# A gated cross-attention and FP4 feed-forward layer: attention by batch, full fp32 products instead of split halves, and a new order at the end

**Profile.** One profiled execution on the slowest core, in us unless ns is written; L12 is line 12 of the kernel. 1 busy time (PEld: TensorE's weight loads), 2 busy tenths in 40 slices (PEclk: granted clock), 3 DMA queues, 4 the chain that ended last, 5 costly groups with the idle time before them and its releaser, 6 DMA issues.

```text
span 125.7 us, 2102 instructions; the slowest of 8 cores (120.6 to 125.7 us)
## 1 busy us (share of the span) xinstructions
PE 101.0 (80%) x638; PEld 76.0 (60%) x638; DVE 87.4 (70%) x194; ACT 56.9 (45%) x175; POOL 74.2 (59%) x93
## 2 busy tenths in 40 slices
PE   6708999879967199979899935798999899999810
PEld 6606999745635177745777713796756566776400
DVE  0036855930888996999985842956999999888560
ACT  4020009939232349635330303436865366978520
POOL 8101957007802988999965360253579799886530
PEclk9995589999999559999657998559999999999995
DMA  1999699999999710000000000000000000000003
GB/s 27 176 258 296 230 310 333 191 258 228 170 228 210 178 48 0 0 0 5 0 0 3 0 10 5 5 0 0 3 0 5 0 0 0 0 8 0 3 5 125
DMA packets 4871, 10.43 MB, mean 83 GB/s; under 512 B 1000, under 2 KB 1256, under 8 KB 4728
## 3 DMA queue, kind: packets, MB, share of 16 engines
q1 hardware_dynamic: 4856, 10.25, 33.1%
HBM read 9.83 MB, written 0.41 MB: 82 GB/s over the span
## 4 chain that ended last, share of the span: by engine, by line
PE 23%; DVE 20%; DMA 18%; POOL 11%; SPq 11%; issue 10%; ACT 4%; DVEq 0%; ACTq 0%
DMA scale_lo<-in_down_scales 18%; PE bank L952 5%; PE bank L1073 5%; POOL part_gate L350 4%; PE bank L942 4%; DVE word_tmp L609 3%; POOL part_up L350 3%; DVE part_gate L770 3%; PE bank L919 3%; PE bank L836 2%; SPq L241 2%; POOL wdn_hi L332 2%; SPq L249 2%; DVE codes_up L607 2%; DVE codes_up L615 2%
## 5 line engine op out<-in xcount | busy, mean ns | idle before, releaser
L1073 PE MATMUL bank<-mT_hi,codes_up 128*128 128x200 f16 (+1 forms) x112 | 18.2, 243 | 4.1 <-issue 3.1
L332 POOL TENSOR_TENSOR wdn_hi<-codes_down,scale_hi 128x512 fp32r<-128x512 fp8e4 x11 | 14.1, 1280 | 8.2 <-DVE scale_lo L630 8.2
L1073 PE MATMUL bank<-mT_lo,codes_up 128*128 128x200 f16 (+1 forms) x112 | 18.0, 240 | 0.7 <-issue 0.7
L1073 PEld LDWEIGHTS bank<-mT_hi,codes_up 128*128 128x128 fp8e4 x112 | 11.1, 103 | 8.7 <-issue 6.4
L350 POOL TENSOR_TENSOR part_gate<-part_gate 128x200 f32<-128x200 f32 (+1 forms) x14 | 7.9, 567 | 11.2 <-DVE part_gate L770 11.1
L332 POOL TENSOR_TENSOR wdn_lo<-codes_down,scale_lo 128x512 fp32r<-128x512 fp8e4 x11 | 13.7, 1245 | 0.0
L770 DVE SCALAR_TENSOR_TENSOR part_gate<-bank,scale,part_gate 128x200 f32<-128x200 f32 (+1 forms) x28 | 9.3, 373 | 5.5 <-PE bank L1073 3.4
L862 PE MATMUL bank<-ctxT,wk_sb 128*128 128x192 f32 x32 | 8.9, 449 | 4.3 <-DMA wk_sb<-in_wk 4.3
L410 ACT ACTIVATE probs<-bank,nmax 100x96 f32<-100x96 f32 x32 | 8.3, 344 | 8.8 <-DVE nmax L639 8.8
L520 ACT ACTIVATE part_gate<-bank,scale 128x200 f32<-128x200 f32 (+1 forms) x28 | 9.3, 382 | 6.2 <-PE bank L1073 6.2
L1073 PEld LDWEIGHTS bank<-mT_lo,codes_up 128*128 128x128 fp8e4 x112 | 11.3, 104 | 0.9 <-issue 0.9
(11 more groups left out here) (106 smaller groups left out, 247.2 us busy)
## 6 DMA issues: line engine op xcount, KB each, us to landing
scale_lo<-in_down_scales SPq DMA_DIRECT2D x1, 1408.0 KB, 22.8
wk_sb<-in_wk SPq DMA_DIRECT2D x4, 256.0 KB, 7.3
wq_sb<-in_wq SPq DMA_DIRECT2D x4, 256.0 KB, 7.3
wv_sb<-in_wv SPq DMA_DIRECT2D x4, 256.0 KB, 9.3
wg_sb<-in_wg SPq DMA_DIRECT2D x1, 1024.0 KB, 15.1
wo_sb<-in_wo SPq DMA_DIRECT2D x1, 1024.0 KB, 27.5
codes_up<-in_up_words SPq DMA_DIRECT2D x2, 384.0 KB, 22.2
codes_down<-in_down_words SPq DMA_DIRECT2D x2, 352.0 KB, 14.6
```

The costliest lines, as they stand in the source:

```text
L332: nc.gpsimd.tensor_tensor(wdn[half][:, c, :], code, scales, ALU.mult).then_inc(s_wdn, 1)
L1073: last = nc.tensor.matmul(product(step, i, k), code, mT[half][:, k, cols], start=half == HI, stop=half == LO)
```

**Old kernel.**

| | us |
|---|---|
| median of 3 executions, slowest core | 128.46 (127.35 to 129.37) |
| span of the profiled execution, slowest of its 8 cores | 125.7 (the cores: 120.6 to 125.7) |
| busy: TensorE matmul / VectorE / GpSimd / ScalarE | 101.0 / 87.4 / 74.2 / 56.9 |
| first pass of the feed-forward products starts | about 74 |
| last down product ends | about 120 |
| DMA over the first 45 us | 10.25 MB |

**Reference program.**

```python
# x [16,100,512], ctx [16,361,512], mask [16,361] (True = key may be used); H = 512, 16 heads of 32
def xattn(h, ctx, mask):                     # h = layernorm(x)
    h = rmsnorm(h) * norm_w
    q, k, v = h @ wq.T, ctx @ wk.T, ctx @ wv.T
    attn = softmax(where(mask, q k^T / sqrt(32), -inf))      # nan -> 0
    return sigmoid(h @ wg.T) * ((attn @ v) @ wo.T)

def ffn(h):                                  # h = layernorm(x)
    w_gu, w_down = dequant_fp4(...)          # [2*1408, 512] and [512, 1408], a scale per 128 inputs
    gate, up = split(h @ w_gu.T)
    y = (silu(gate) * up) @ w_down.T
    return y / sqrt(mean(y * y) + 1e-6)

x = x + tanh(g_xattn) * xattn(layernorm(x), ctx, mask)
x = x + tanh(g_ffn) * ffn(layernorm(x))
```

**Patch.**

- Attention goes by batch: 16 small products of 32 rows by 96 keys per batch (one per head, no block-diagonal keys), two row-maximum instructions over two banks each, 16 exps that also give the row sums, transposes head by head, and the product with the values made transposed, so its result needs no transpose; the inverse of the sums is turned instead.
- `wv`, `wg`, `wo`, the keys' context and the tokens are used as whole fp32; the halves and the instructions that make them are gone.
- The down weights are scaled once, as one fp32 copy. The down product is turned: the weights are the stationary operand, tokens are the 200 moving columns, and y comes out as 4 blocks of 128 by tokens, which is turned back at the end with an identity times tanh(g_ffn).
- ScalarE takes silu itself, with one activation, in place of a tanh and VectorE's (tanh + 1) times gate.
- Two steps stand alone on each batch instead of three (13 steps). Batch 1's second norm is applied by a diagonal matrix in the turning product. The squares of y are summed by TensorE. Output goes in halves through two queues.
- Loads: x, identity, norm weights and gate scalars are one transfer, behind the first block of keys; context and `wk` come together; the up words come before `wg`, the down scales last. The branch is decided early: keys run ahead of it.

The core of the diff:

```diff
-DECODE_JOBS = [("d", 0, 4), ("d", 4, 4), ("d", 8, 3), ("u", 0, 2), ("u", 2, 2), ...
+DECODE_JOBS = [("u", 0, 2), ("u", 2, 2), ("u", 4, 2), ("u", 6, 2), ("d", 0, 4), ("d", 4, 4), ("d", 8, 3), ...
-ALONE = 3
+ALONE = 2
...
-                for p, (a, w) in enumerate(PASSES):
-                    if a == LO:
-                        pe.wait_ge(s_hlo, step + 1)
-                    last = nc.tensor.matmul(Y[b][0:L, :], hT[a][:, step % RING, tokens(b)], wdn[w][:, c, :], ...
+                for j in range(KT):
...
+                    last = nc.tensor.matmul(to, wdn[:, c, 128 * j:128 * j + 128], hidden[:, step % RING, cols],
+                                            start=start and j % 2 == 0, stop=step in LAST_DOWN, skip_group_check=True)
...
+            def project_gate(b, to):
+                pe.wait_ge(s_w["wg"], 16)
+                for k in range(KT):
+                    last = nc.tensor.matmul(to[0:L, :], xT[:, k, tokens(b)], W["wg"][:, k, :], start=k == 0, stop=k == KT - 1)
+                last.then_inc(s_gp, 1)
...
+                for hg in range(HG):
+                    for h in range(HPG):
+                        rows = slice(HD * h, HD * h + HD)
+                        last = nc.tensor.matmul(bank[h][0:L, TAIL * hg:TAIL * hg + TAIL], qT[rows, hg, tokens(b)],
+                                                kT[rows, hg, TAIL * b:TAIL * b + TAIL], ...
...
+                        last = nc.tensor.matmul(ATTN[b][rows, L * hg:L * hg + L], values[:, b, 128 * hg + HD * h:128 * hg + HD * h + HD],
+                                                pT[:, b, h, L * hg:L * hg + L], start=True, stop=True)
...
-                nc.scalar.activation(tgate[:, step % 2, cols], part[step % 2][0][0][:, cols], ACT.Tanh, scale=0.5).then_inc(s_tg, 1)
+                nc.scalar.activation(hidden[:, step % RING, cols], part[step % 2][0][0][:, cols], ACT.Silu).then_inc(s_sg, 1)
...
-                nc.vector.scalar_tensor_tensor(hidden[:, step % 2, cols], tgate[:, step % 2, cols], 1.0, part[step % 2][0][0][:, cols],
-                                               ALU.add, ALU.mult).then_inc(s_sg, 1)
...
+            with pe.If(heads_short(pe)):
+                queries()
+                scores(0)
+                tail_values(0, (0, 1, 2, 3))
+                turn_probs(0, 0)
+                turn_probs(0, 1)
+                tail_values(1, (0, 1))
+                turn_probs(0, 2)
+                scores(1)
+                tail_values(1, (2, 3))
+                turn_probs(0, 3)
+                turn_inverse(0)
+                attend(0)
+                project_gate(0, GATES[0])
+                turn_probs(1, 0)
...
+                project_out(0, OUT[0], slice(0, D))
+                turn_inverse(1)
+                attend(1)
+                project_gate(1, GATES[1])
+                turn_norm2(0, TURNED2, range(KT), 1)
+                project_out_halves(1)
+                feed_forward()
```

More of the change, by code:

```diff
@@ L123, in build @@
         qT = sb("qT", [128, HG, T], F32)
[L124 to L129, removed]
+        kT = sb("kT", [128, HG, TK], F32)
+        mb = sb("mb", [128, B, TAIL], BF16)
@@ L155, in build @@
+        full_mb = sb("full_mb", [128, MP], BF16)
+        full_probs = sb("full_probs", [L, MP], F32)
+        full_pT = sb("full_pT", [TAIL, CHUNKS, L], F32)
+        full_o = sb("full_o", [L, 128], F32)
+        mn, yout = xn, gate
         mT = [sb(f"mT_{half}", [128, KT, T], F16) for half in ("hi", "lo")]
         word_tmp = sb("word_tmp", [128, 512], I32)
-        scale_hi = sb("scale_hi", [128, FT * D], F16)
         scale32 = sb("scale32", [128, FT, 2, KT], F32)
-        wdn = [sb(f"wdn_{half}", [128, FT, D], F32R) for half in ("hi", "lo")]
+        wdn = sb("wdn", [128, FT, D], F32)
@@ L172, in build @@
-        Q_BANK = (6, 7, 4, 5)
[L173 to L179, removed]
+        warm_silu = sb("warm_silu", [128, 1], F32)
+        hidden = sb("hidden", [128, RING, T], F32)
@@ new lines, in build @@
+        TURNED2 = bank[6]
+        JOB, SCORES, TURNEDG, OT = bank[0], bank[2], bank[4], bank[1][:, 0:L]
+        PV = bank[6][:, 0:VW]
+        GATEG, OUTG = (bank[5], bank[5]), bank[3]
+        Q_BANK = (6, 7, 4, 5)
+        FLAGS = bank[0][:, 0:B]
+        OUT_HALVES = (bank[0], bank[1])
+        PRODUCTS = [bank[i] for i in (4, 5, 2, 3, 1, 0)]
+        PLACES = []
+        for step in range(len(STEPS)):
+            PLACES += [(step, i, half) for i in (range(2) if step >= ALONE else (None,)) for half in range(2)]
+            if step == NORM2_AT:
+                PLACES += [("turned", half) for half in range(2)]
@@ new lines, in build, with place, ring_bank @@
+        PLACES += [("late", half) for half in range(2)] + [("sums",)]
+        RING_PLACES = len(PRODUCTS)
+        def place(step, i, k):
+            return PLACES.index((step, i if step >= ALONE else None, k // 2))
+        def ring_bank(what):
+            return PRODUCTS[PLACES.index(what) % RING_PLACES]
+        NORM2_BANKS = [ring_bank(("turned", half)) for half in range(2)]
+        YT = psum[:, 6:8, 0:2 * T]
+        YT_LATE = [ring_bank(("late", half)) for half in range(2)]
+        Y = (bank[6], bank[7])
@@ L248, in _, with load_rows @@
[L248 to L251, removed]
+            def load_rows(name, w, blocks, loaded):
+                sp.dma_start(W[name][:, blocks.start:blocks.stop, :], w[128 * blocks.start:128 * blocks.stop, :].rearrange("(k p) n -> p k n", p=128))\
+                  .then_inc(loaded, 16)
@@ new lines, in _ @@
+            with pool.If(heads_short(pool)):
+                pool.wait_ge(s_coef, 1)
+                spread_inverse(0)
+                spread_inverse(1)
+            with pool.Else():
+                pool.wait_ge(s_coef, 1)
+            pool.wait_ge(s_tanh, 1)
+            nc.gpsimd.tensor_scalar(gate_ident[:, :], ident, tanhs[:, 1:2], None, ALU.mult).then_inc(s_gi, 1)
+            pool.wait_ge(s_down, FT)
+            for c in range(SCALED_BEFORE[0]):
+                scale_down(c)
+            norm2_rstd(0)
@@ L346, in add_parts @@
+            pool.wait_ge(s_mn, 1)
+            for c in range(*SCALED_BEFORE):
+                scale_down(c)
+            norm2_rstd(1)
             def add_parts(step, i, ready, summed):
@@ new lines, in _ @@
+            for hg in range(HG):
+                act.wait_ge(s_kp, hg + 1)
+                nc.scalar.activation(kT[:, hg, :], bank[hg][:, 0:TK], ACT.Copy).then_inc(s_k, 1)
+            for hg in range(HG):
+                act.wait_ge(s_qp, hg + 1)
+                nc.scalar.activation(qT[:, hg, :], bank[Q_BANK[hg]][:, 0:T], ACT.Copy, scale=HD ** -0.5).then_inc(s_q, 1)
+            with act.If(heads_short(act)):
+                for h in range(HPG):
+                    exp(0, h)
+                probs_T(0, 2)
+                exp(1, 0)
+                probs_T(0, 3)
+                inverse_T(0)
+                exp(1, 1)
+                exp(1, 2)
+                exp(1, 3)
+                gate_tanh(0, GATES[0])
+                for h in range(HPG):
+                    probs_T(1, h)
+                inverse_T(1)
+                silu_table()
+                gate_tanh(1, GATES[1])
+                tokens_hi(0, TURNED2, slice(0, KT), 1)
@@ L548, in _ @@
-            hidden_hi(len(STEPS) - 1)
+            for step in range(ALONE):
+                scale_products(step, 0)
+                scale_products(step, 1)
+            for half in range(2):
+                tokens_hi(1, NORM2_BANKS[half], slice(2 * half, 2 * half + 2), 2 + half)
+            for step in range(ALONE):
+                gate_part_silu(step)
+            for step in range(ALONE, len(STEPS) - 1):
+                scale_products(step, 0)
+                scale_products(step, 1)
+                gate_part_silu(step)
@@ new lines, in _ @@
+            scale_products(len(STEPS) - 1, 0)
+            scale_products(len(STEPS) - 1, 1)
+            gate_part_silu(len(STEPS) - 1)
+            act.wait_ge(s_yp, 1)
+            nc.scalar.activation(yT[:, :, :].rearrange("p (j i) t -> p j (i t)", j=2), YT, ACT.Copy).then_inc(s_ye, 1)
+            act.wait_ge(s_ye, 1)
+            nc.scalar.activation(ysq[:, :, tokens(0)], yT[:, :, tokens(0)], ACT.Square).then_inc(s_sq, 1)
+            for half in range(2):
+                act.wait_ge(s_yT1, 1 + half)
+                blocks = slice(2 * half, 2 * half + 2)
+                nc.scalar.activation(ysq[:, blocks, tokens(1)], yT1[:, blocks, :], ACT.Square).then_inc(s_sq, 1)
@@ new lines, in _ @@
+            for half in range(2):
+                tokens_lo(1, NORM2_BANKS[half], slice(2 * half, 2 * half + 2), 2 + half)
+            scale_adds(1, 0)
+            scale_adds(1, 1)
+            times_up(0)
+            for step in range(ALONE, len(STEPS)):
+                scale_adds(step, 0)
+                if step == len(STEPS) - 1:
+                    add_parts(step, 0, 4 * step + 2, s_gs)
+                times_up(step - 1)
+                scale_adds(step, 1)
```

(95 more changed lines are left out.)

977 lines of the change are left out of this document (419 added, 558 removed).

**Forecast.** It took TensorE and VectorE as both close to full in the attention, and a ring of TensorE, VectorE and GpSimd in the feed-forward. 128.5 - 7 (attention) - 5 (feed-forward) - 0.5 (end) = 116 us, range 108 to 123.

**Outcome.** Faster: a run takes 26.6% less time than it did.

The kernel after takes 94.35 us (93.69 to 95.26, 6 executions) against 128.21 us before (127.35 to 129.72, 6 executions): a ratio of 0.734, with an interval from 0.731 to 0.738. The profiled span went from 125.7 to 91.9 us, and the eight cores, which lay between 120.6 and 125.7 us, now lie between 90.5 and 91.9 us. The median of the eight fell by 30.9 us (121.8 to 90.9); the rest of the 33.8 us is that no core lags far behind the others any more.

The account below looks back on a forecast made before the run.

Parts of the forecast that it names:

- The price of whole fp32 operands: Value, gate and output products: one fp32 call of 512 columns takes an estimated 0.88 us; 24 cost 4.3 us more.
- The bound of the feed-forward step: Feed-forward: TensorE's 2.8 us then bound a step of about 3.3 us; nine steps gain about 0.4 us each.
- the whole stage: Feed-forward: nine steps gaining about 0.4 us each, and 1.5 us for one step alone fewer, give 5 us.
- the sum: Whole kernel: 128.5 us less 7 for attention, 5 for feed-forward and 0.5 for the end gives 116 us.
- The attention: From 34 to 68 us, TensorE and VectorE close to full; the change takes 7 us off.
- Small products: Attention: small head-by-head scores without zero blocks give about 4 us back.
- The granted clock: Attention, 34 to 68 us: engines are busy at a granted clock near 0.8.
- VectorE's gain: Attention: VectorE loses halves, cuts and scattered small instructions, about 12 us by estimate.
- TensorE's waits of 6.1 us: Attention: TensorE's waits of 6.1 us in the 34 us from 34 to 68 us shrink.
- The end: End of the kernel: output in halves gives 0.5 us.
- The way to the other side: Attention: serial chain, 6 us new waits, fp32 calls at half clock (twice 4.3 us); 131 to 132 us; slower 0.04.

**Why the prediction was right in direction and far off in size.**

**The price of whole fp32 operands was right.** The forecast was 0.88 us for a call of 512 columns. A gate product of four calls took 3.61 us after, 0.90 us each.

**The bound of the feed-forward step was right, its start was not seen.** The forecast was that 2.8 us of TensorE would bound a step; the steps of the kernel after start every 2.75 us. It had put a step of the kernel before at about 3.3 us; the eight steps on both batches took 3.06 us each (24.5 us), and the nine after 2.67 us each (24.1 us), which is the 0.4 us a step that was forecast. Five us were forecast for the whole stage and it gave 7.7 us (42.98 to 35.25). Cut where the steps on both batches begin and end, the part ahead of them went from 9.8 to 4.8 us and the part behind them from 8.7 to 6.4 us. The part ahead had run at a granted clock of 0.65 before, which the sum had no term for. With one more VectorE and one more GpSimd instruction in each step the kernel after took 99.84 us, so the lighter steps are what lets TensorE set the pace.

**The attention was mis-sized: 7 us forecast, 22.9 us measured.** Four terms were wrong or missing.

- Small products were forecast to give about 4 us, counting only the zeros that are no longer multiplied in the scores. That four such calls run side by side was left out, and so were the value products. Scores and values took 3.1 us after where they took 15.9 us before. With only the order of those calls exchanged, so that neighbours share rows or columns of the array, the kernel took 100.71 us instead of 94.35 us.
- The granted clock was taken as a property of the stretch, about 0.8. It was half in two stretches of 6.4 and 6.9 us in which TensorE worked for 3.4 and 6.9 us, so an estimated 5 us (half of the 10 us of work) came back as the clock stayed at 1.00. With the small filling products behind the first keys and around the second norm left out of the kernel after, the clock fell to 0.50 again on seven of the eight cores, behind the keys on three and behind the norm on four, and it took 97.87 us.
- VectorE's gain was counted as its own instructions, about 12 us; its busy time in the attention fell by 15.4 us. Its remaining ones also became faster: a decoding instruction took 1.21 us beside GpSimd and 0.43 us without. With 14.6 us of GpSimd work that nobody reads put beside VectorE, the kernel after took 98.25 us.
- The forecast let TensorE's waits of 6.1 us shrink. Over the whole attention they were 10.6 us and went to 0.4 us; 3.07 us of them is a gap behind the branch, which the trace before showed and the sum didn't use, and one wait of 3.3 us stood behind the load of the down scales. With TensorE's feed-forward steps put inside the arms of the branch, and nothing else, the gap was gone on all eight cores and the median of their spans fell by about 2.4 us.

**The first 25 us were not in the sum.** The last query product came 3.9 us earlier: the kernel before waited 4.3 us for its key weights and then worked at half clock, with 0.86 over the stretch against 1.00. **The end gave nothing.** Half a microsecond was forecast off it; it grew from 5.95 to 6.69 us.

**The way to the other side didn't come.** The forecast feared new waits of 6 us in the chain of maximum, exp and turning, and fp32 calls at half clock. TensorE waited for 0.4 us and its clock was 1.00. The sum given for it doesn't come out either: 128.5 + 8.6 + 6 - 5.5 is 137.6 us and not 131 to 132.

**The main cause of the measured outcome** is that TensorE's attention shrank from 52.1 to 29.2 us, 22.9 of the 34 us: 10.2 us of waits are gone, an estimated 5 us were lost to the half clock, and the remaining 7.7 us are less work at full clock, where packed small products pay for longer fp32 calls. No single edit carries it. Whole operands in the attention of the kernel before, alone, took 125.05 us against 128.86 us, with VectorE still full beside a GpSimd that still scaled the down weights twice; filling products in its waits, alone, took 127.45 us against 128.86 us, no clear difference, with VectorE just as full. Undone together on the kernel after, the order of the small products, the filling products and GpSimd's idleness beside VectorE brought back 8.9 us. How the 10.2 us of waits divide among their causes isn't shown: going by batch (fewer steps that wait for one another), the later load of the down scales and the new places of decoding weren't run alone and stay argued from the waits.

**What to carry to other kernels.**

Where two engines are both near full and the clock dips, don't price a change by the engine time that it removes alone: look at what each removal lets the others do. Here two single edits of the kernel before gave 3.8 us and nothing clear, and the whole change 34 us. Look for one instruction that occurs at two durations, and at who runs beside it in the slow case. Small products of 32 rows or 32 columns should be issued so that neighbours use different parts of the array; the order of two loops was worth 6.4 us of the time, 5.0 us of it in the small products themselves.

**What the runs showed of the hardware that wasn't expected.**

- A VectorE instruction on 128 x 512 int32 took 0.43 us alone and 1.37 us beside GpSimd's subtractions; one with two SBUF operands went from 0.69 to 1.57 us.
- TensorE stood still for 3.1 to 3.4 us on each of the eight cores between the end of a branch's arm and the first instruction behind the branch; with the code inside the arms the wait was gone on all of them.
- In the kernel with the heads one after another the four cores of one die stood at a granted clock of 0.81 from about 18 to 22 us while TensorE was busy, and those of the other die at 1.00. One of the four then fell to 0.50 from 23.5 to 26.5 us, behind the 2.61 us of its 32-row products; the other seven ran the same products without such a fall. Its cause stays open.
- Sixteen fp32 products of 32 rows by 96 columns took 0.70 us with neighbours on different rows and 2.00 us with neighbours on the same rows, both at full clock; sixteen with 32 columns out took 0.82 to 0.89 us and 1.92 to 1.97 us.
